# Halved loads of two weight matrices, and keys' products with the contracted chunks outside

**Profile.** How to read it: one execution, slowest core, us unless ns; L and a number is a source line. 1 busy time by engine, 2 the same in 40 slices (tenths; PEclk the granted TensorE clock), 3 DMA queues, 4 the chain that set the end, 5 groups by cost and what they waited for, 6 DMA issues and landing times.

```text
span 367.0 us, 6529 instructions
## 1 busy us (share of the span) xinstructions
PE 358.4 (98%) x2332; PEld 305.2 (83%) x2332; DVE 219.4 (60%) x364; ACT 210.6 (57%) x378; POOL 133.7 (36%) x133
## 2 busy tenths in 40 slices
PE   7999998999999999999999999999999999999996
PEld 4586797869869868778898988989899889998985
DVE  4959878787799865448877743434415244343344
ACT  2353649589797584875767475545464355546321
POOL 5574041600200622047284480723173415513420
PEclk9999999999999999999999999999999999999999
DMA  6999117617337017000230300000000000000014
GB/s 198 337 371 215 59 39 163 138 41 161 113 80 165 7 45 164 16 0 3 57 56 3 58 1 0 2 1 2 0 2 0 2 2 1 0 3 0 2 57 171
DMA packets 34144, 25.08 MB, mean 68 GB/s; under 512 B 18369, under 2 KB 29378, under 8 KB 34114
## 3 DMA queue, kind: packets, MB, share of 16 engines
q1 hardware_dynamic: 33440, 24.66, 25.7%
q10 hardware_dynamic: 674, 0.02, 0.1%
HBM read 12.87 MB, written 3.15 MB: 44 GB/s over the span
## 4 chain that ended last, share of the span: by engine, by line
PE 91%; SPq 3%; DMA 2%; issue 1%; ACT 1%; DVE 0%; DVEq 0%
PE slot L589 89%; SPq L513 2%; DMA xyz_n<-in_ctx 1%; DMA q_stack<-shiftT 1%; SPq L542 1%; PE slot L712 1%; ACT k_blk_hi L981 1%; PE slot L744 1%; DVE x_lo L1309 0%; DVE points L1380 0%; SPq L572 0%; ACT x_hi L934 0%; PE slot L692 0%; SPq L459 0%; PE slot L761 0%
## 5 line engine op out<-in xcount | busy, mean ns | idle before, releaser
L1116 POOL TENSOR_TENSOR p_lo<-p_full,p_hi 128x512 fp32r<-128x512 f32 x64 | 81.9, 1299 | 156.3 <-ACT p_hi L1057 91.2
L1375 DVE TENSOR_TENSOR u_lo<-slot,u_hi 128x512 fp32r<-128x512 f32 x64 | 42.8, 686 | 54.7 <-ACT u_hi L1080 54.5
L1380 DVE SCALAR_TENSOR_TENSOR points<-slot,points 128x512 f32<-128x512 f32 x64 | 43.5, 688 | 52.6 <-PE slot L589 52.5
L1080 ACT ACTIVATE u_hi<-slot 128x512 fp32r<-128x512 f32 x64 | 36.2, 594 | 62.9 <-PE slot L589 62.7
L589 PE MATMUL slot<-adj,u_lo 128*128 128x512 f32 x256 | 66.1, 392 | 0.0
L589 PE MATMUL slot<-adj,u_hi 128*128 128x512 f32 x256 | 66.0, 392 | 0.0
L589 PE MATMUL slot<-fs_hi,p_hi 128*128 128x256 f32 x256 | 64.2, 284 | 0.0
L589 PE MATMUL slot<-fs_lo,p_hi 128*128 128x256 f32 x256 | 64.0, 283 | 0.0
L589 PEld LDWEIGHTS slot<-adj,u_lo 128*128 128x128 f32 x256 | 46.7, 188 | 9.5 <-issue 0.4
L589 PEld LDWEIGHTS slot<-adj,u_hi 128*128 128x128 f32 x256 | 46.3, 188 | 8.5
L589 PEld LDWEIGHTS slot<-fs_hi,p_hi 128*128 128x128 f32 x256 | 48.9, 191 | 1.3 <-issue 0.4
(11 more groups left out here) (155 smaller groups left out, 559.7 us busy)
## 6 DMA issues: line engine op xcount, KB each, us to landing
q_stack<-q_hi SPq DMA_DIRECT2D x32, 128.0 KB, 2.4
x_in<-in_xT SPq DMA_DIRECT2D x8, 256.0 KB, 5.3
q_stack<-q_lo SPq DMA_DIRECT2D x16, 128.0 KB, 2.3
out_points<-points SPq DMA_DIRECT2D x8, 256.0 KB, 2.0
loraB_raw<-in_lora_BT SPq DMA_DIRECT2D x1, 1024.0 KB, 7.6
wk<-in_WkT SPq DMA_DIRECT2D x1, 1024.0 KB, 10.0
wq_raw<-in_WqT SPq DMA_DIRECT2D x1, 1024.0 KB, 9.9
wv<-in_WvT SPq DMA_DIRECT2D x1, 1024.0 KB, 10.8
```

Of the source, the lines that this page charges most:

```text
L1080: act.activation(half_of(u_hi[:, u], i % 2), bank("wa", b, i // 2, i % 2), ACT.Copy)\
L1116: pool.tensor_tensor(lo[:, cut], full[:, cut], hi[:, cut].bitcast(F32), ALU.subtract)\
L1375: dve.tensor_tensor(half_of(u_lo[:, u], i % 2), bank("wa", b, i // 2, i % 2), half_of(u_hi[:, u], i % 2).bitcast(F32), ALU.subtract).then_ ...
L1380: dve.scalar_tensor_tensor(pts, bank("ga", b, i // 2, i % 2), 1.0 / (TOPK + 1), pts, ALU.mult, ALU.add).then_inc(points_ready, 1)
```

**Old kernel.**

- measured time: 370.23 us (median of 3; lowest 370.11)
- profiled execution: 368.87 us, with a span of 367.0 us
- busy share: TensorE 98%, VectorE 60%, ScalarE 57%, GpSimd 36%
- granted TensorE clock: 1.00 over the span
- chain that ended last: TensorE 91% of the span
- TensorE's waits up to 75 us: 1.6 for the identity, 1.2 in 2 "issue" gaps, 0.9 for the first context load, 0.5 for `shift`, 0.5 for `low`, 0.3 for `x_lo`
- first update product (`ua0`): starts at 23.79 us

**Computes.**

```python
# stage 0: router and low-rank update
w = softmax(einsum('bsh,nh->bsn', x, router_W) + router_b)
a_sum = einsum('bsh,arh->bsr', x, ctx)                  # (4, 256, 64)
y = einsum('bsr,nhr->bsnh', a_sum, lora_B)
x = nan_to_num(x + 0.5 * einsum('bsn,bsnh->bsh', w, y))
# stage 1: cross attention, 32 heads of 16
Q = x @ Wq.T + bq;  K = ctx_masked @ Wk.T + bk;  Vv = ctx @ Wv.T + bv
...
x = layernorm(x + (attn @ Vv) @ Wo.T + bo) * ln_g + ln_b
# stages 2 and 3, each: 8 nearest neighbours of ctx's 512 columns, then four blocks
p = leaky_relu(points)
points = (w_center[i] @ p + sum_of_8_neighbours(w_neighbor[i] @ p)) / 9 + points
```

**Change tried.** The loads of `wk` and of `loraB_raw` are each issued as two transfers of two chunks with a semaphore each. The keys' loop is turned round: the contracted chunk k is the outer loop, so all four column chunks take k = 0 first, and the wait for the second half of `wk` stands in front of k = 2; `start` is now given once to a bank. ScalarE makes the high part of the update's weights in two instructions instead of one, and GpSimd's low part follows half by half. The first steps of updates, queries and output wait for two of the four low chunks, and the next step waits for all four.

```diff
@@ -291,7 +291,7 @@
         psum = [stack.enter_context(nc.psum_tensor(f"slot{k}", [P, 2 * BANK], F32)) for k in range(BANKS // 2)]
 
         loads = {}
-        for name in ("ctxT", "routerW", "wk", "wv", "loraB", "wq", "wo", "fs", "rb", "bv", "ln", "bq", "bk",
+        for name in ("ctxT", "routerW", "wk0", "wk1", "wv", "loraB0", "loraB1", "wq", "wo", "fs", "rb", "bv", "ln", "bq", "bk",
                      "bo_col", "mask_all", "mask_col", *(f"x{b}_{h}" for b in range(B) for h in range(2)), "xyz0", "xyz1", "xyz2", "xyz3"):
             loads[name] = sem(f"load_{name}")
 
@@ -484,9 +484,11 @@
                 elif name in ("xyz0", "xyz1"):
                     load_xyz(int(name[3:]))
                 elif name == "loraB":
-                    load(loraB_raw[:], chunks(lora_BT), name)
+                    for half in range(2):
+                        load(loraB_raw[:, 2 * half:2 * half + 2], chunks(lora_BT)[:, 2 * half:2 * half + 2], f"loraB{half}")
                 elif name == "wk":
-                    load(wk[:], chunks(WkT), name)
+                    for half in range(2):
+                        load(wk[:, 2 * half:2 * half + 2], chunks(WkT)[:, 2 * half:2 * half + 2], f"wk{half}")
                 elif name == "wq":
                     load(wq_raw[:], chunks(WqT), name)
                 elif name == "wv":
@@ -669,12 +671,13 @@
                     mm(bank("mb", b)[:, 0:B * V], ones_row[:], mask_row[:], True, True).then_inc(mask_spread, 1)
                 elif kind == "keys":
                     ps = both_banks("keys", b)
-                    loaded(pe, "wk")
                     pe.wait_ge(ctx_filled, 1)
-                    for c in range(KC):
-                        for k in range(KC):
+                    for k in range(KC):
+                        if k % 2 == 0:
+                            loaded(pe, f"wk{k // 2}")
+                        for c in range(KC):
                             last = mm(ps[:, c * B * V:(c + 1) * B * V], wk[:, k, c * P:(c + 1) * P], ctx_m[:, k, :],
-                                      k == 0, k == KC - 1)
+                                      k == 0 and c % 2 == 0, k == KC - 1)
                     last.then_inc(keys_done, 1)
                 elif kind == "values":
                     ps = both_banks("values", b)
@@ -714,10 +717,11 @@
                             last.then_inc(mixed_done, 1)
                 elif kind == "ua":
                     after(pe, mixT_lo_ready, "ml", b, 0)
-                    pe.wait_ge(loraB_lo_ready, KC)
+                    pe.wait_ge(loraB_lo_ready, 2)
                     split_products(cols_of("ua", b), loraB_hi, loraB_lo, mixT_hi, mixT_lo, (0, 1), range(KC))\
                         .then_inc(update_first, 1)
                 elif kind == "ub":
+                    pe.wait_ge(loraB_lo_ready, KC)
                     after(pe, mixT_lo_ready, "ml", b, 1)
                     split_products(cols_of("ua", b), loraB_hi, loraB_lo, mixT_hi, mixT_lo, (2, 3), (0, 1))\
                         .then_inc(update_half, 1)
@@ -726,10 +730,11 @@
                         .then_inc(update_done, 1)
                 elif kind == "qa":
                     after(pe, x1_lo_ready, "xl", b, 0)
-                    pe.wait_ge(wq_lo_ready, KC)
+                    pe.wait_ge(wq_lo_ready, 2)
                     split_products(cols_of("qa", b), wq_hi, wq_lo, x1_hi, x1_lo, (0, 1), range(KC))\
                         .then_inc(query_first, 1)
                 elif kind == "qb":
+                    pe.wait_ge(wq_lo_ready, KC)
                     after(pe, x1_lo_ready, "xl", b, 1)
                     split_products(cols_of("qa", b), wq_hi, wq_lo, x1_hi, x1_lo, (2, 3), (0, 1))\
                         .then_inc(query_half, 1)
@@ -796,8 +801,7 @@
                         last = mm(ps[:, c * S:(c + 1) * S], row_of[rows, c % 2, :], inv_sums[rows, :], True, True)
                     last.then_inc(norm_done, 1)
                 elif kind in ("oa", "ob", "oc"):
-                    if kind == "oa":
-                        pe.wait_ge(wo_lo_ready, KC)
+                    pe.wait_ge(wo_lo_ready, 2 if kind == "oa" else KC)
                     after(pe, att_lo_ready, "al", b, 0 if kind == "oa" else 1)
                     for t in {"oa": (0, 1), "ob": (0,), "oc": (1,)}[kind]:
                         for k in (0, 1) if kind == "oa" else (2, 3):
@@ -879,8 +883,10 @@
                     loaded(act, f"xyz{b}", 2)
                     act.activation(xyz_n[b][V:P, :], xyz_n[b][0:V, :], ACT.Square).then_inc(sq_ready, 1)
                 elif kind == "lbh":
-                    loaded(act, "loraB")
-                    act.activation(flat(loraB_hi), flat(loraB_raw), ACT.Copy).then_inc(loraB_hi_ready, 1)
+                    for half in range(2):
+                        loaded(act, f"loraB{half}")
+                        act.activation(half_of(loraB_hi, half), half_of(loraB_raw, half), ACT.Copy)\
+                           .then_inc(loraB_hi_ready, 1)
                 elif kind == "wqh":
                     loaded(act, "wq")
                     act.activation(flat(wq_hi), flat(wq_raw), ACT.Copy).then_inc(wq_hi_ready, 1)
@@ -1143,8 +1149,10 @@
                 elif kind == "zb":
                     pool.memset(k_blk_hi[:].bitcast(F32), 0.0).then_inc(k_blk_zero, 1)
                 elif kind == "lbl":
-                    pool.wait_ge(loraB_hi_ready, 1)
-                    low_part(loraB_lo[:], loraB_raw[:], loraB_hi[:], KC, loraB_lo_ready)
+                    for half in range(2):
+                        pool.wait_ge(loraB_hi_ready, half + 1)
+                        cut = slice(2 * half, 2 * half + 2)
+                        low_part(loraB_lo[:, cut], loraB_raw[:, cut], loraB_hi[:, cut], 2, loraB_lo_ready)
                 elif kind == "wql":
                     pool.wait_ge(wq_hi_ready, 1)
                     low_part(wq_lo[:], wq_raw[:], wq_hi[:], KC, wq_lo_ready)
```

**Estimate beforehand.** TensorE was taken to bound the kernel, busy for 358.4 of the 367.0 us span. Taking the keys' 0.4 us gap off gave 370.2 - 0.4 = 369.8 us, with a range of 369.1 to 370.7 us.

**After the run.** Run time stayed within half a per cent, down by 0.3%.

The changed kernel takes 368.64 us (median), the kernel before, in the same comparison, 369.63 us. The medians differ by 1.0 us. The ratio is 0.997, with a 95% interval of 0.9959 to 0.9982: about 1.1 us less (0.003 x 369.63), and between 0.7 and 1.5 us. That is under 2%, though clear of no change, and 368.64 us lies under the forecast range of 369.1 to 370.7 us. The profiled execution took 368.51 us, with a span of 366.7 us (before: 368.87 and 367.0 us).

The account below looks back on a forecast made before the run.

Parts of the forecast that it names:

- Gain: 0.4 us: TensorE in front of the keys' first product: keys start at about 14.0 us instead of 14.39 us, 0.4 us less.
- The 0.44 us: Idle TensorE time between the distance products' end at 13.96 us and the keys' first product at 14.39 us.
- The base, 370.2 us: Time of the kernel before, from which the forecast subtracted the 0.4 us gain to get 369.8 us.
- The first half lands more than a microsecond earlier: Keys' weights in halves: first half lands more than a microsecond before the whole load's about 14.3 us.
- The other touched waits end nothing: Update weights' low part, split ScalarE copy, queries and output: all ready before needed, so no gain from these waits.
- the 0.3 us estimated: ScalarE's split copy of the update's weights: some 0.3 us more, ending near 14.0 us, before the router's exponentials at 14.16 us.
- The gain passes to the end: TensorE is busy nearly without a gap, so the keys' 0.4 us should come off the whole time.
- The way to a slower kernel: Keys' products changing PSUM region run slower: 10% on 7.14 us gives 370.5 us, 20% 371.2 us; over 2% slower: 0.01.

**Why the prediction was wrong.**

The main cause of the gain is the one that was forecast: TensorE, which works through a fixed list almost without a gap, had stood idle in front of the keys' products until all of their 1 MB of weights had landed, and now starts on the first half. With that part of the change alone the kernel was at 0.998 of the time before (0.997 to 0.999), 0.7 us less. With all parts but that one it was at 1.0005 (0.9987 to 1.0024), and with all parts at 0.997 (0.9959 to 0.9982). With the same weights loaded one place later, where the wait is longer, it took 371.88 us whole and 369.76 us in halves. The turned loop with the load whole (0.9991, 0.9979 to 1.0002) and two transfers that are both waited for (0.9993, 0.9979 to 1.0006) can't be told from no change, nor quite from the keys' part; but neither brings anything near the 2.1 us of the later place. What failed is the size, and the base that it was taken from.

- **"Gain: 0.4 us", the gap in front of the keys.** This term was mis-sized: the full change measured 1.0 to 1.1 us and the keys' part alone 0.7 us (0.4 to 1.1). The step that failed is that one trace was taken for the kernel. In the four traces in which all the weights had to be there first, with the loads in their original order, the wait was 0.5, 0.8, 0.8 and 0.05 us. It moves because both of its ends move: the landing of the same load (14.3 and 14.9 us) and the end of the work in front, which comes later where TensorE comes to full speed later. The trace used for the forecast had 0.5 us by this measure, near the mean of the four, so a wait of 0.5 us explains the keys' part within its interval, but not the 1.0 us of the full change. Where the remaining few tenths come from stays open.
- **How the gap was read.** The 0.44 us were counted from the end of the record of the distance products, 12.03 + 1.93 = 13.96 us. Where nothing waits, the next products start 1.77 us behind the start of that group, with the record still running (12.18 to 13.95 us, record until 14.11 us). The other limit was the read of the bank by VectorE, over at 13.84 us, behind which the keys can start by about 13.90 us. So the gap in that trace was 14.39 - 13.90 = 0.5 us. The Trainium skill, "TensorE: Matmul & The Clock Gate", section "Single matmul latency", gives a bf16 matmul a constant part of 166 ns at full clock on top of its columns. The 0.16 us by which the record outlasts the next start are of that size, though the ends of records are modelled by the profile and so are no measurement of it.
- **The base, 370.2 us.** It was the median of three runs; over 20 runs the kernel before stands at 369.6 us. From there a gain of 0.4 us would have given 369.2 us. These 0.6 us and the missing 0.6 us of gain together put the result under the range.
- **The first half lands more than a microsecond earlier.** Borne out: with the loads in their original order the first half was there at 12.7 to 13.3 us, the whole load at 14.3 to 14.9 us. The second half came at 14.8 to 15.3 us, later than the whole load in the kernel before, and the keys ask for it 3.5 us behind their start.
- **The other touched waits end nothing.** The update's weights in halves, and updates, queries and output waiting for half their low parts, gave 1.0005 (0.9987 to 1.0024) by themselves. ScalarE's two copies cost 0.1 us more (1.99 against 1.90 us), not the 0.3 us estimated. What these parts add once the keys don't wait stays open: the full change had 0.997 twice, the keys' part alone 0.998, and the intervals overlap. None of the traces shows a wait that they shorten, and all three with these parts have one at a later query product that is 0.3 us longer.
- **The gain passes to the end.** Right for large shifts: with the keys' weights two places later in the order of loads the products behind them began 5.8 us later (27.14 against 21.38 us), and the median rose by 5.3 us. For tenths of a microsecond single traces don't show it: the products over stacked keys and queries began at 72.46 and 72.48 us, without and with the gain.
- **The way to a slower kernel, products that change their PSUM region each time.** It doesn't exist here: the 32 records took 7.14 us in both orders, and the kernel with only the loop turned had 0.9991 (0.9979 to 1.0002).

**What to carry to other kernels.**

Where the engine that bounds the kernel waits for one large load, find the wait by the distance between starts, compared with a place or a run where nothing waits, not from the modelled end of a record, and ask what else bounds the start. Look at more than one execution, since the landing of the load and the end of the work in front each move by about as much as such a gap is long. For the same reason take the base from more than three runs. A half with its own signal pays if the loop can use up the first half before it asks for the second; here that took the contracted chunks outside, at no cost that could be seen. Moving the whole load forward instead only pays if what it overtakes is not waited for: here it moved 3 us of delay to the update's weights, and the gain was lost at the queries.

**What the runs showed of the hardware.**

- A 1 MB transfer issued at 4.25 us behind the same loads took 10.0 us to land in one execution and 10.6 us in another; one issued at 4.77 us took 9.5 us. The Trainium skill, "DMA: Bandwidth & Descriptors", section "Latency and other measured facts", gives the access to HBM as 0.2 us on average and 2 us at high load. A landing that moves by half a microsecond under load fits in that; how much of it is HBM no run here shows.
- In the first 9 to 12 us TensorE worked at half its later pace, and the moment of the change differed from execution to execution of the same work. Eight products on x with 256 columns each took 1.89 us in the kernel before and 2.44 and 3.00 us in two executions of the changed kernel, with x in place by 9.2 us at the latest. This moves the start of the steps behind by up to a microsecond (distance products at 12.03, 12.18 and 13.09 us).
- A wait can cost more than its length. Behind idle gaps of 2.4 and 3.9 us on TensorE, the granted clock of the next stretch was under full, and the keys' products took 8.6 and 9.4 us instead of 7.0 us. In the traces with gaps of 1.4 and 0.9 us it stayed at 1.00. It isn't the same in every execution: with the load whole and one place later (2.4 us gap in the trace) the mean granted clock was 0.995 or less in 6 of 12 executions, and with halves in the same place (1.4 us gap in the trace) in 3 of 12. The stretches of the kernel with the 2.4 us gap:

```profile
12.00:16.00 4.00, 2.08 (x6) 0.78 (x6) 3.07 (x12) 2.92 (x4) 1.70 (x2) 1.00 1.05 303
16.00:20.00 4.00, 3.52 (x9) 2.87 (x10) 3.90 (x9) 0.00 (x0) 3.83 (x5) 0.57 1.11 335
20.00:24.00 4.00, 4.00 (x20) 3.53 (x19) 0.72 (x2) 0.00 (x0) 2.95 (x9) 1.00 1.06 379
```

  A mean of 0.57 is nearly all of the stretch at the lower of the two levels, 1.2 GHz. The Trainium skill, "TensorE: Matmul & The Clock Gate", section "What's actually happening", says that the clock is half rate by default and that activity releases it; the rows agree, since it fell behind an idle gap and was back while the products went on. So halves may do more than save a wait: with this order of loads the clock fell in 3 of 12 executions instead of 6 of 12, counts too small to say more.
